# A tuned recurrent-attention kernel: fewer and earlier small VectorE tasks among the row maxima

**Profiler page.** One profiled execution on the slowest core, in us unless ns is written; L12 is line 12 of the kernel. 1 busy time (PEld: TensorE's weight loads), 2 busy tenths in 40 slices (PEclk: granted clock), 3 DMA queues, 4 the chain that ended last, 5 costly groups with the idle time before them and its releaser, 6 DMA issues.

```text
span 1680.5 us, 26971 instructions
## 1 busy us (share of the span) xinstructions
PE 1480.5 (88%) x9722; PEld 522.9 (31%) x9722; DVE 1467.1 (87%) x2650; ACT 1253.7 (75%) x2407; POOL 323.5 (19%) x418
## 2 busy tenths in 40 slices
PE   8888988988989889898888988989888888889886
PEld 6423323332323323223232322323223223233332
DVE  7888899899898998989889898998989988889882
ACT  2577777777777777777777777777777777777776
POOL 2211103111312122130211303122130221200210
PEclk9999999999999999999999999999999999999998
DMA  5221211031311113121131211213120132110100
GB/s 132 65 58 40 52 42 35 21 78 35 78 28 37 51 33 78 35 58 29 28 78 35 71 35 27 61 33 79 35 58 23 34 77 53 33 38 19 29 21 27
DMA packets 66755, 78.81 MB, mean 47 GB/s; under 512 B 5440, under 2 KB 37312, under 8 KB 66624
## 3 DMA queue, kind: packets, MB, share of 16 engines
q1 hardware_dynamic: 66624, 77.09, 18.4%
HBM read 14.16 MB, written 8.39 MB: 13 GB/s over the span
## 4 chain that ended last, share of the span: by engine, by line
PE 55%; DVE 39%; issue 5%; ACT 1%; POOL 0%; POOLq 0%; DVEq 0%; ACTq 0%
PE MX L660 19%; PE CT L699 16%; DVE top_own L828 16%; DVE top_past L828 12%; PE Z L551 4%; PE Z L637 3%; PE Z L635 3%; PE Z L640 3%; DVE ctx_past L874 2%; DVE hT L897 2%; DVE hg L893 2%; DVE recip L865 2%; PE Z L626 1%; PE Z L630 1%; PE Z L609 1%
## 5 line engine op out<-in xcount | busy, mean ns | idle before, releaser
L744 ACT ACTIVATE probs<-SC 128x512 f32<-128x512 f32 x2024 | 1091.4, 599 | 297.4 <-PE SC L682 293.4
L828 DVE TENSOR_REDUCE top_past<-MX 128x2 f32<-128x512 f32 x1024 | 648.1, 686 | 88.5 <-PE MX L660 80.3
L828 DVE TENSOR_REDUCE top_own<-MX 128x1 f32<-128x512 f32 x1000 | 635.1, 684 | 75.6 <-PE MX L660 68.6
L660 PE MATMUL MX<-stack_rk,stack_rq 32*128 32x512 f32 x960 | 290.6, 494 | 33.6 <-DVE top_past L828 32.0
L660 PE MATMUL MX<-stack_k,stack_q 32*128 32x512 f32 x1000 | 289.2, 495 | 23.8 <-DVE top_own L828 22.2
L682 PE MATMUL SC<-stack_q,stack_k 32*128 32x512 f32 x1024 | 305.7, 496 | 0.0
L682 PE MATMUL SC<-stack_rq,stack_rk 32*128 32x512 f32 x960 | 288.4, 495 | 0.0
L699 PE MATMUL CT<-probs,past_values 128*32 128x512 f32 x2048 | 273.9, 607 | 5.0 <-ACT probs L744 5.0
L699 PE MATMUL CT<-probs,values 128*32 128x512 f32 x2048 | 274.2, 608 | 0.0
L660 PEld LDWEIGHTS MX<-stack_rk,stack_rq 32*128 32x128 f32 x960 | 112.7, 181 | 353.0 <-DVE top_past L828 311.8
L660 PEld LDWEIGHTS MX<-stack_k,stack_q 32*128 32x128 f32 x1000 | 110.8, 182 | 354.8 <-DVE top_own L828 298.2
(11 more groups left out here) (123 smaller groups left out, 1205.8 us busy)
## 6 DMA issues: line engine op xcount, KB each, us to landing
stack_q<-parts_q SPq DMA_DIRECT2D x64, 256.0 KB, 4.5
stack_k<-parts_k SPq DMA_DIRECT2D x64, 256.0 KB, 5.1
stack_rq<-parts_rq SPq DMA_DIRECT2D x60, 256.0 KB, 4.5
x_in<-x SPq DMA_DIRECT2D x16, 256.0 KB, 2.7
g_d<-g_new SPq DMA_DIRECT2D x16, 256.0 KB, 2.0
g_late<-g_d SPq DMA_DIRECT2D x16, 256.0 KB, 2.7
x_late<-x SPq DMA_DIRECT2D x16, 256.0 KB, 3.1
out<-x_late SPq DMA_DIRECT2D x16, 256.0 KB, 2.3
```

Source lines behind the costliest of these rows:

```text
L660: nc.tensor.matmul((MX[BANK[n]] if wide is None else (MX + SC)[wide])[:], qs[rows, group, st * 128:(st + 1) * 128], ks[rows, group, :], st ...
L744: nc.scalar.activation(probs[:, beat % PBUF, u, :], (SC[BANK[n]] if wide is None else all_banks[wide])[:], ACT.Exp, scale=SCALE).then_inc( ...
L828: nc.vector.tensor_reduce(top[kind][:, half, u, :, c, st], (MX[BANK[n]] if maxima_bank(s, n) is None else (MX + SC)[maxima_bank(s, n)])[:] ...
```

**Starting point.**

- three runs, median: 1682.77 us
- profiled execution, its own time: 1682.33 us
- profiled span: 1680.5 us
- TensorE matmul busy: 1480.5 us (88%)
- VectorE busy: 1467.1 us (87%), of it maxima 648.1 + 635.1 us, each about 685 ns
- ScalarE busy: 1253.7 us (75%)
- GpSimd busy: 323.5 us (19%)
- chain that ended last: PE 55%, DVE 39%, issue 5%, ACT 1%
- VectorE idle before maxima, released by TensorE: 80.3 + 68.6 us
- ScalarE copy of 128x512 from PSUM to SBUF (U): 602 ns
- GpSimd operation on 128x512 (ctx_sum): 1273 ns
- granted TensorE clock, mean: 0.994

**Task.**

```python
xn = layernorm(x)
q, k, v = heads(xn @ Wq + bq), heads(xn @ Wk + bk), heads(xn @ Wv + bv)
output = merge(softmax(q @ k.T * SCALE) @ v) @ Wo + bo
rq = heads(output @ Wrq + brq)
rk, rv = heads(past @ Wrk + brk), heads(past @ Wrv + brv)   # two past states
rec = merge(softmax(rq @ rk.T * SCALE) @ rv).mean(axis=0)
gate = sigmoid(concat(output, rec) @ Wg + bg)
s = output * (1 - gate) + rec * gate
g = silu((silu(xn @ wg.T) * (xn @ wu.T)) @ wd.T)
x = x + s * g
```

**Change tried.**

- **Contexts:** the two products that divide a context tile by its sums become one of twice the size. Its output order changes, so ctx_past is laid out anew and Wo's rows are permuted to suit ctx_own.
- **Values:** the bias of v is no longer added on VectorE; since each attention row sums to one, Wo's product with it is added once to bo (a small task "bias" at the start). ScalarE copies v instead, in two pieces.
- **Statistics:** for all sequences but the first, VectorE's bn_stats and bn_aggr are dropped. GpSimd folds the rows in halves, seven steps for the mean and seven for the squares, and normalizes, in 20 dependent steps where it had six instructions.
- **Order:** VectorE takes a small result after one maximum of the beat, except for "ffn gate" and "ffn y" (after two, as before).

```diff
@@ -156,7 +156,7 @@
              15: ("ffn up 2", i + 1)}
     pool = [("max past 1", i - 1), ("split rq", i), ("max own 0", i + 1), ("xn", i + 2)]
     sync = [("load late", i - 1), ("max past 1", i - 1), ("stack rq", i), ("max own 0", i + 1)]
-    return Slot(("past", i - 1), ("own", i + 1), small, pool, sync, stats=(4, i + 2))
+    return Slot(("past", i - 1), ("own", i + 1), small, pool, sync)
 
...
@@ -289,10 +285,11 @@
 
         W = sb("W", [128, 9, H], F32)
         Wq, Wk, Wv, Wo, Wrq, Wrk, Wrv, Wg_own, Wg_past = (W[:, n, :] for n in range(9))
-        cols = sb("cols", [128, 6], F32)
-        bq, bk, bo, brq, brk, bg = (cols[:, n:n + 1] for n in range(6))
+        cols = sb("cols", [128, 7], F32)
+        bq, bk, bo, brq, brk, bg, bv = (cols[:, n:n + 1] for n in range(7))
+        bo_all = sb("bo_all", [128, 1], F32)
...
@@ -330,7 +328,7 @@
         U = sb("U", [128, 2, S], F32)
         recip = sb("recip", [128, ST, QUAD, 2], F32)
         ctx_own = sb("ctx_own", [128, ST, H], F32)
-        ctx_past = sb("ctx_past", [128, PAST, ST, H], F32)
+        ctx_past = sb("ctx_past", [128, ST, GROUPS, QUAD, PAST, D], F32)
         ctx_sum = sb("ctx_sum", [128, ST, H], F32)
         ctxT = sb("ctxT", [128, S], F32)
...
@@ -417,7 +416,8 @@
 
         def sum_contexts(e, ops, i):
             e.wait_ge(emptied["ctx past"], (4 * i + 4))
-            ops.tensor_tensor(ctx_sum[:], ctx_past[:, 0], ctx_past[:, 1], ALU.add).then_inc(rsum_done, 1)
+            halves = ctx_past[:].rearrange("p s g q w d -> p (s g q) w d")
+            ops.tensor_tensor(ctx_sum[:].rearrange("p s (g d) -> p (s g) d", d=D), halves[:, :, 0, :], halves[:, :, 1, :], ALU.add).then_inc(rsum_done, 1)
 
         def mix(e, ops, i):
...
@@ -597,6 +597,8 @@
                     last = transposes(Z, x_late)
                 elif kind == "past k":
                     last = nc.tensor.matmul(Z[:], Wrk, rT[:], start=True, stop=True)
+                elif kind == "bias":
+                    last = nc.tensor.matmul(Z[:, 0:1], Wo, bv, start=True, stop=True)
                 elif kind == "past v":
                     for st in range(ST):
...
@@ -772,10 +774,22 @@
                 elif kind in ("max own", "max past"):
                     nc.scalar.activation(topT[kind[4:]][:, n, :], Z[0:TOPS[kind[4:]], 0:128],
                                          ACT.Copy).then_inc(emptied[kind], 1)
+                elif kind == "v":
+                    if i == 0:
+                        act.wait_ge(values_ready, 6)
+                    if i - 1 > 0:
+                        act.wait_ge(beats_done, BEATS * (stage("own", i - 2) + 1))
+                    for a in range(2):
+                        last = nc.scalar.activation(
+                            values[i % 2][:, :, 8 * a:8 * a + 8, SLOT * a:SLOT * a + D],
+                            Zt[:, :, 64 * a:64 * a + 64].rearrange("p s (h d) -> p s h d", d=D), ACT.Copy)
+                    last.then_inc(emptied[kind], 1)
+                elif kind == "bias":
+                    nc.scalar.activation(bo_all[:], Z[:, 0:1], ACT.Identity, bias=bo).then_inc(emptied[kind], 1)
                 elif kind == "ctxT":
                     nc.scalar.activation(ctxT[:], Z[:], ACT.Copy).then_inc(emptied[kind], 1)
                 elif kind == "o":
-                    nc.scalar.activation(oT[o_buffer(i)][:], Z[:], ACT.Identity, bias=bo).then_inc(emptied[kind], 1)
+                    nc.scalar.activation(oT[o_buffer(i)][:], Z[:], ACT.Identity, bias=bo_all[:]).then_inc(emptied[kind], 1)
                 elif kind == "rctxT":
 
                     nc.scalar.activation(rT[:], Z[:], ACT.Copy, scale=1.0 / PAST).then_inc(emptied[kind], 1)
...
@@ -840,20 +854,7 @@
                         last = nc.vector.tensor_tensor(
                             past_values[:, 2 * a:2 * a + 2, :, SLOT * a:SLOT * a + D],
                             Zt[:, 2 * a:2 * a + 2, :].rearrange("p s (h d) -> p s h d", d=D),
-                            brows[:, 1:2, :].rearrange("p o (h d) -> p o h d", d=D).to_broadcast([128, 2, HEADS, D]),
-                            ALU.add)
-                    last.then_inc(emptied[kind], 1)
-                elif kind == "v":
-                    dve.wait_ge(filled[kind], (i + 1))
-                    if i == 0:
-                        dve.wait_ge(values_ready, 6)
-                    if i - 1 > 0:
-                        dve.wait_ge(beats_done, (BEATS * (stage("own", i - 2) + 1)))
-                    for a in range(2):
-                        last = nc.vector.tensor_tensor(
-                            values[i % 2][:, :, 8 * a:8 * a + 8, SLOT * a:SLOT * a + D],
-                            Zt[:, :, 64 * a:64 * a + 64].rearrange("p s (h d) -> p s h d", d=D),
-                            brows[:, 0:1, 64 * a:64 * a + 64].rearrange("p o (h d) -> p o h d", d=D).to_broadcast([128, ST, 8, D]),
+                            brows[:].rearrange("p o (h d) -> p o h d", d=D).to_broadcast([128, 2, HEADS, D]),
                             ALU.add)
                     last.then_inc(emptied[kind], 1)
                 elif kind in ("ctx own", "ctx past"):
...
@@ -864,17 +865,13 @@
                     zc = Z[:].rearrange("p (s q c) -> p s q c", s=ST, q=QUAD)
                     nc.vector.reciprocal(recip[:], zc[:, :, :, D:D + SLOT + 1:SLOT]).then_inc(recip_done[k2], 1)
                     dve.wait_ge(recip_done[k2], nth(name, i))
-                    for a in range(2):
-                        if k2 == "own":
-                            c0 = (FIRST_HEAD[2 * n + a]) * D
-                            dst = ctx_own[:, :, c0:c0 + QUAD * D]
-                        else:
-                            c0 = FIRST_HEAD[n] * D
-                            dst = ctx_past[:, a, :, c0:c0 + QUAD * D]
-                        last = nc.vector.tensor_tensor(dst.rearrange("p s (q d) -> p s q d", d=D),
-                                                       zc[:, :, :, SLOT * a:SLOT * a + D],
-                                                       recip[:, :, :, a:a + 1].to_broadcast([128, ST, QUAD, D]), ALU.mult)
-                    last.then_inc(emptied[kind], 1)
+                    if k2 == "own":
+                        dst = ctx_own[:].rearrange("p s (n q a d) -> p n s q a d", n=2, a=2, d=D)[:, n]
+                    else:
+                        dst = ctx_past[:, :, FIRST_HEAD[n] // QUAD]
+                    nc.vector.tensor_tensor(dst, zc[:, :, :, 0:2 * SLOT].rearrange("p s q (a c) -> p s q a c", c=SLOT)[:, :, :, :, 0:D],
+                                            recip[:].rearrange("p s q (a o) -> p s q a o", o=1).to_broadcast([128, ST, QUAD, 2, D]),
+                                            ALU.mult).then_inc(emptied[kind], 1)
                     if name == "ctx past 3" and last_sequence:
                         sum_contexts(dve, nc.vector, i)
                 elif kind == "rctxT" and last_sequence:
...
@@ -902,15 +899,12 @@
                     nc.vector.scalar_tensor_tensor(out=g_new[:], in0=tanh_f[:], scalar=1.0, in1=Z[:],
                                                    op0=ALU.add, op1=ALU.mult).then_inc(emptied[kind], 1)
 
-            def statistics(i):
-
-                dve.wait_ge(x_loaded, (16 * i + 16))
+            def statistics():
+                dve.wait_ge(x_loaded, 16)
                 for st in range(ST):
                     last = nc.vector.bn_stats(bn[:, st, :], x_in[:, st, :])
                 last.then_inc(bn_done, 1)
-                dve.wait_ge(bn_done, (i + 1))
-                if i > 0:
-                    dve.wait_ge(xn_made, i)
+                dve.wait_ge(bn_done, 1)
                 for st in range(ST):
                     last = nc.vector.bn_aggr(mean_var[:, st, :], bn[:, st, :])
                 last.then_inc(stats_done, 1)
...
@@ -919,15 +913,15 @@
                 for k, slot in enumerate(slots):
                     for b in range(BEATS):
                         M = slot.maxima_of(b)
+
+                        after = (2 if late and order(late[0])[0] in ("ffn gate", "ffn y") else 1)
                         if M:
-                            for j in (0, 1):
+                            for j in range(after):
                                 take_maxima(*M[0], stage(*M[0]), M[1], j)
-                        if slot.stats and slot.stats[0] == b:
-                            statistics(slot.stats[1])
                         if late:
                             small_task(*late)
                         if M:
-                            for j in (2, 3):
+                            for j in range(after, QUAD):
                                 take_maxima(*M[0], stage(*M[0]), M[1], j)
                         late = slot.small.get(b)
...
@@ -1019,21 +1013,42 @@
                     pool.wait_ge(emptied[n], (i + 1))
                     split(flat[n], parts[n], *((KEY_HIGH, KEY_LOW) if n == "k" else (QUERY_HIGH, QUERY_LOW)),
                           split_steps[n], 2 * i)
```

(87 more changed lines are left out.)

**Effect.** Change in run time: -3.6%.

The changed kernel took 1622.49 us (median of four runs, 1621.78 to 1624.02) beside 1683.38 us for the kernel before in the same comparison. The ratio is 0.9642 with a 95% interval of 0.9625 to 0.9658: 3.6% faster. The profiled execution took 1622.75 us, its span is 1620.9 us, and TensorE's mean granted clock is 0.996 of full speed (0.994 before).

A forecast was written before the change was run, and what follows sets the result against it. The prediction took a loop between VectorE (87% busy) and TensorE, with waits hanging on VectorE's work and its place in the beat, to bound the kernel: 1682.8 - 37 - 23 = about 1622 us, range 1592 to 1660.

The forecast's parts named there:

- work taken from VectorE, 37 us: On VectorE: 45.7 us of work disappear, of which four fifths, 37 us, reach the end.
- the order, 23 us: TensorE's waits before Z: taking small results one maximum earlier covers nearly every wait, counted as 23 us.
- the amount of VectorE work removed: On VectorE: statistics, additions of the values' bias and paired products, together 45.7 us of work gone.
- statistics 18.7: On VectorE: the statistics of 15 sequences, 15/16 of 13.8 + 6.1 us, go: 18.7 us.
- the values' additions 12.0: On VectorE: the additions of the values' bias go, 12.0 us.
- the merged product 15.0: On VectorE: 96 pairs at 2 x 286 ns become single products of about 416 ns, saving 0.156 us each, 15.0 us.
- four fifths: Share of the 45.7 us taken to reach the end, because some beats have slack in the bank ring.
- This discount: Order counted as only 23 us: a maximum is pushed back each time and VectorE soon becomes the limit.
- GpSimd's 20-step norm: Before x's transposes: GpSimd's longer norm takes 12 us and fits with some 3 us to spare.
- Its slow case: GpSimd's folding steps take twice the estimate; TensorE waits some 8 us before x's transposes in 12 or so sequences: about 1730 us.
- ScalarE's two copies of values: On ScalarE: the copies add perhaps 13 us to an engine with room.

**Why the prediction was right, and two of its terms were not.**

**The main cause.** Taking a small result one maximum earlier is worth more than half of the gain. With that order alone on the kernel before, the time fell by 36.0 us; with it alone undone in the changed kernel, it rose by 33.6 us. VectorE empties the one bank Z of small results one maximum (0.60 to 0.64 us) earlier, and TensorE stands still before its next small task for that much less. Its idle time before Z released by past contexts, own contexts, the FFN's products, values and x_late, the final sum, was 29.9 + 12.0 + 28.2 + 10.5 + 6.7 = 87.3 us before, and 8.5 us in the kernel with the order alone. Taking only the FFN's up products after two maxima again brought 25.7 us of that idle time and 11.6 us of the time back. Less work on VectorE gives the rest: the kernel with everything but the order was 26.3 us faster than before. Undone one by one in the changed kernel, the statistics cost 12.7 us, the values' bias 7.9 us and the second product 6.5 us. With the order's 33.6 us these add up to 60.7 us, for a measured difference of 60.9 us. Brought to one granted clock, the statistics cost about 10 us instead, and by estimate the sum is about 57 us for 58.

**The sum came out, its terms did not.** The prediction added two terms: work taken from VectorE, 37 us, and the order, 23 us. 1622 us was forecast and 1622.5 us measured, but the runs give 26 and about 35 us, so two errors cancel. That the forecast lies so near is luck; that the gain came, from both of these mechanisms, is not.

**The step that failed first: the amount of VectorE work removed.** The prediction took it as 45.7 us (statistics 18.7, the values' additions 12.0, the merged product 15.0), from durations of single instructions and groups' busy times, and let four fifths of it reach the end. What counts is how long VectorE is held, from one start to the next start. These are places in the kernel before, on VectorE's timeline:

```profile
679.84 0.86 DVE L909 BATCH_NORM_STATS2 bn<-x_in 128x6 f32<-128x128 f32 x4
680.73 0.38 DVE L915 BATCH_NORM_AGGREGATE mean_var<-bn 128x2 f32<-128x6 f32 x4
681.03 1.26 DVE L828 TENSOR_REDUCE top_own<-MX 128x1 f32<-128x512 f32 x2
...
765.14 0.75 DVE L853 TENSOR_TENSOR values<-Z,brows 128x256 f32<-128x256 f32 x2
765.80 2.61 DVE L828 TENSOR_REDUCE top_past<-MX 128x2 f32<-128x512 f32 x4
```

A sequence's statistics hold VectorE for 681.03 - 679.84 = 1.19 us, 15 times 17.9 us. The additions hold it for 765.80 - 765.14 = 0.66 us, 16 times 10.6 us. The merged product saves 0.07 us, 96 times 6.7 us, where the prediction had 15.0: the two products hold VectorE for 0.41 us and the single one for 0.34 us, by the median of all 96 places. That makes 35.2 us, not 45.7. Of these 26.3 us reached the end, three quarters, so the assumed four fifths were about right for the three together. The amount was too large, and the product was most of that error. By part the share is not even: at an equal clock about 10 of the statistics' 17.9 us, 8 of the additions' 10.6 and 6 of the product's 6.7. The measured time of the kernel with two products again, 6.5 us more, is known to about 4 us either way, so the trace's 0.07 us carries this point and the run agrees with it.

The Trainium skill, "Perfetto Trace Analysis", section "Optimizing Scalar/DVE Operations", says that the fixed part of an instruction's profiled latency is about twice what it costs the engine, since the second half overlaps with the next instruction. The traces agree that there is such an overlap: maxima last 0.685 us each and follow one another every 0.60 to 0.64 us.

**The second step: the order at 23 us.** The prediction found the waits in the right place, 29.9 us for past contexts and 28.2 for the FFN's products with smaller sums beside them, and nearly all of them went, as it said: of 87.3 us 8.5 are left. But it discounted them to 23 us, because a maximum is pushed back each time. This discount was a guess, and too large. With the order alone, 79 us of idle time before Z went and 36 us reached the end, 0.46 us for each. For the up products alone it is 11.6 of 25.7 us, nearly the same share.

Where the rest stayed, the busy times show. With the order alone they are:

```profile
PE 1516.4 (92%) x9722; PEld 538.5 (33%) x9722; DVE 1459.2 (89%) x2650; ACT 1254.7 (76%) x2407; POOL 322.8 (20%) x418
```

TensorE was idle for 1680.5 - 1480.5 = 200 us of the span before and for 1642.6 - 1516.4 = 126 us here, 74 us less. But its busy time grew by 36 us for the same 9722 matmuls, whose durations add up to the same 5121 us in both traces. So half of the idle time that was taken away came back as matmuls that are spread out. That fits a TensorE that still has to wait for VectorE to free the banks of maxima. Waits of TensorE's weight loads for maxima, in the kernel before (engine, line, releaser, then us in total, times, longest us):

```profile
PEld MX L660 <- DVE top_past L828: 334.5, 467, 1.2
PEld MX L660 <- DVE top_own L828: 298.2, 407, 1.7
```

and in the kernel with the order alone:

```profile
PEld MX L660 <- DVE top_past L828: 344.4, 518, 1.0
PEld MX L660 <- DVE top_own L828: 315.8, 471, 1.0
```

They are 27.5 us longer in sum. These waits overlap with running matmuls, so they are not a cost in the same coin, and that they alone spread the matmuls out is argued and not shown.

**What was feared did not come.** The prediction estimated GpSimd's 20-step norm at 12 us, with some 3 us to spare before x's transposes; it takes 10.9 us and leaves 2.1 us. Its slow case, 1730 us, hung on steps twice as long; its own terms, 12 waits of 8 us on top of 1622, give 1718 us. ScalarE's two copies of values take 11.1 us in all, against 13 us estimated; how much of that costs time was not separated, but moving the additions off VectorE gained 7.9 us net of it.

**What to carry to other kernels.**

When many small results share one bank, measure the producer's idle time before that bank by releaser. Moving the consumer's instruction one place forward in program order adds no instruction, and it gave 34 to 36 us here, more than removing 35 us of work, which gave 26. It shortens each wait by no more than the one instruction that it passes (0.6 us here). Where the consumer is nearly as busy as the producer, don't count the whole of the idle time: in this kernel a little under half of it came back. Price an instruction on a busy engine by the distance from its start to the next start, and not by its duration: here merging two short products saved 0.07 us and not 0.15 us. Before a difference of a few microseconds is given a cause, compare the granted clocks: here 0.002 in the mean was worth 2 us.

**What was not expected of the hardware.**

GpSimd takes 1273 ns for a 128x512 float32 operation with two different operands (the sum of the two halves of ctx_past, before), but 1042 ns when one operand is a broadcast column (xn from x_in and means) or both are the same (the squares). The profile's spans on GpSimd are rough, but the 15 of each kind agree within 10 ns. Three of the norm's 20 steps are of the cheaper kind, 0.7 us together. The prediction didn't say how its 12 us were added up, so how much of the shorter norm this explains stays open: another step, the power that makes rstd, takes 1.04 us for a 128x4 tile, where the norm's other operations of that size take about 0.2 us. The Trainium skill, "GPSIMD Engine Reference", section 3.1, ascribes the cost of a two-input operation to two reads that share one port, for tensors of 2048 elements; no run here shows whether that explains the 231 ns.

VectorE kept its pace beside the busier GpSimd: maxima took 685 and 683 ns, as before the change (686 and 684), although GpSimd's busy time rose by 75.9 us.
